# A DLRM tower in fp32: weights loaded in pieces, a one-row result, and a two-place buffer for ScalarE's products

### Which function is being tuned?

```python
e = jnp.stack([tbl_f[ids[:, f]] for f in range(39)], axis=1)   # 1024 x 39 x 16

xk, outs = e, []
for W in (f0, f1, f2):                       # each (fields * g) x 128
    z = jnp.einsum('bfd,bgd->bfgd', e, xk).reshape(b, f * g, d)
    xk = jnp.einsum('bpd,pm->bmd', z, W)     # 1024 x 128 x 16
    outs.append(xk)
z = jnp.sum(jnp.concatenate(outs, axis=1), axis=-1)            # 1024 x 384

h = jnp.concatenate([z, dense_ctx], axis=1)                    # 1024 x 400
h = jnp.maximum(h @ W_top1 + b_top1, 0.0)
h = jnp.maximum(h @ W_top2 + b_top2, 0.0)
y = h @ W_top3                                                 # 1024 x 1
```

### What does the change do?

Four things change. `w2` is loaded in 13 pieces of three fields, one behind each pair load of chunks 3 and 4 (seven pairs per chunk, the last pair of chunk 4 has none). The MLP's weights are loaded in 9 transfers, behind the seven pair loads of chunk 5. The result of the last tile is made as one row (`top3` is the stationary operand and `h2` moves), copied as 128 values of one partition and stored as one row. ScalarE's products of slots 2, 5 and 7 go in turn to two places of a new tile `later`; before it writes a place ScalarE waits until GpSimd has folded what was there. `prod` keeps only the first slot and the running sum; the tile in which `wl` lands at the start is `later` too.

```diff
+W2_PARTS = 13
+W2_WITH = (3, 4)
+TOP_WITH = 5
+LATER = 2
...
-        prod = sb("prod", [P, 2, 2, GF * NA * P])
+        prod = sb("prod", [P, 2, 2, GF * P])
+        later = sb("later", [P, LATER, 2, GF * P])
...
+        def later_at(q, a):
+            return ((NA - 1) * q + a - 1) % LATER
+
+        def folded(v):
+            return (NA + 1) * (v // (NA - 1)) + v % (NA - 1) + 1
...
+            def w2_part(v):
+                fs = slice(FIELDS // W2_PARTS * v, FIELDS // W2_PARTS * (v + 1))
+                sp.dma_start(w2[:, fs, :], t_w2[:, fs, :]).then_inc(s_w2, LAND)
+
+            def top_part(v):
+                if v == 0:
+                    sp.wait_ge(s_zeros, 1)
+                if v < 3:
+                    pieces = ((top1[:, v, :], t_top1[P * v:P * v + P, :]),)
+                elif v < 5:
+                    k = slice(2 * (v - 3), 2 * (v - 3) + 2)
+                    pieces = ((top2[:, k, :],
+                               t_top2.rearrange("(k p) n -> p k n", p=P)[:, k, :]),)
+                elif v == 5:
+                    pieces = ((top1c[0:CTX, :], t_top1[3 * P:3 * P + CTX, :]), (top3[:, :], t_top3))
+                else:
+                    pieces = ((b1[:, :], t_b1), (b2[:, :], t_b2))
+                for dst, src in pieces:
+                    sp.dma_start(dst, src).then_inc(s_top, LAND)
...
                     sp.dma_start(pairs[:, i, :], pair_of(n, i)).then_inc(s_pair[i], LAND)
+                    if n in W2_WITH and PAIRS * (n - W2_WITH[0]) + i < W2_PARTS:
+                        w2_part(PAIRS * (n - W2_WITH[0]) + i)
+                    if n == TOP_WITH:
+                        top_part(i)
...
-                if n == 2:
-                    sp.dma_start(w2[:, :, :], t_w2).then_inc(s_w2, LAND)
-                if n == 3:
-                    sp.wait_ge(s_zeros, 1)
-                    for dst, src in ((top1[:, :, :],
-                                      t_top1[0:3 * P, :].rearrange("(k p) n -> p k n", p=P)),
-                                     (top1c[0:CTX, :], t_top1[3 * P:3 * P + CTX, :]),
-                                     (top2[:, :, :], t_top2.rearrange("(k p) n -> p k n", p=P)),
-                                     (top3[:, :], t_top3), (b1[:, :], t_b1), (b2[:, :], t_b2)):
-                        sp.dma_start(dst, src).then_inc(s_top, LAND)
...
-                        nc.gpsimd.tensor_tensor(part[:, :, 0:wide], part[:, :, 0:wide],
-                                                part[:, :, a * wide:(a + 1) * wide], ALU.add
+                        nc.gpsimd.tensor_tensor(part, part, later[:, later_at(q, a), :, :], ALU.add
                                                 ).then_inc(s_fold, 1)
...
-                last_layer(t)
+                pe.wait_ge(s_h2, t)
+                for n in range(HID2 // P):
+                    mm = nc.tensor.matmul(ps_mlp[0:1, 0:P], top3[:, n:n + 1], h2[:, n, :],
+                                          start=(n == 0), stop=(n == HID2 // P - 1))
+                mm.then_inc(s_y_ps, 1)
...
+                a = ON_ACT.index(k)
+                if a > 0 and (NA - 1) * q + a - 1 >= LATER:
+                    act.wait_ge(s_fold, folded((NA - 1) * q + a - 1 - LATER))
+                to = later[:, later_at(q, a), :, :] if a else prod[:, q % 2, :, :]
...
-                        at = GF * ON_ACT.index(k) + n
-                        ins = nc.scalar.mul(prod[:, q % 2, i, P * at:P * at + P],
+                        ins = nc.scalar.mul(to[:, i, P * n:P * n + P],
...
-                    nc.scalar.copy(y[:, :], ps_mlp[:, 0:1]).then_inc(s_yo, 1)
+                    if t < TILES:
+                        to, src, dst = y[:, :], ps_mlp[:, 0:1], out_t[t - 1]
+                    else:
+                        to, src, dst = (y_row[:, :], ps_mlp[0:1, 0:P],
+                                        out_t[t - 1].rearrange("p o -> o p"))
+                    nc.scalar.copy(to, src).then_inc(s_yo, 1)
                     act.wait_ge(s_yo, t)
-                    act.dma_start(out_t[t - 1], y[:, :]).then_inc(s_out, LAND)
+                    act.dma_start(dst, to).then_inc(s_out, LAND)
```

More of the change, by code:

```diff
@@ L181, in build @@
         y = sb("y", [P, 1])
+        y_row = sb("y_row", [1, P])
         ps_ring = [bank(f"ps_ring{i}") for i in range(RING)]
@@ L304, in _ @@
             sp.dma_start(ws[:, :, :], t_wu).then_inc(s_w0, LAND)
-            sp.dma_start(prod[0:ROWS, 0, 0, 0:PAIRS * P],
+            sp.dma_start(later[0:ROWS, 0, :, :].rearrange("p a b -> p (a b)")[:, 0:PAIRS * P],
                          t_wl.rearrange("p i m -> p (i m)")).then_inc(s_w0, LAND)
@@ L345, in fold @@
                 part = prod[:, q % 2, :, :]
-                wide = GF * P
                 at = (NA + 1) * q
@@ L528, in _ @@
                         if t == 1 and SLOTS * c + u == L3_AT:
-                            pe.wait_ge(s_w2, LAND)
-                            pe.wait_ge(s_top, LAND * 6)
+                            pe.wait_ge(s_w2, LAND * W2_PARTS)
+                            pe.wait_ge(s_top, LAND * 9)
                         tail(t, SLOTS * c + u)
@@ L739, in _ @@
                                     ws[:, :, :].rearrange("p i m -> p (i m)"),
-                                    prod[0:ROWS, 0, 0, 0:PAIRS * P], ALU.add).then_inc(s_ws, 1)
+                                    later[0:ROWS, 0, :, :].rearrange("p a b -> p (a b)")[:, 0:PAIRS * P],
+                                    ALU.add).then_inc(s_ws, 1)
             for i in range(W1_PARTS):
```

### Where does the old version spend its time?

How to read it: one execution, slowest core, us unless ns; L and a number is a source line. 1 busy time by engine, 2 the same in 40 slices (tenths; PEclk the granted TensorE clock), 3 DMA queues, 4 the chain that set the end, 5 groups by cost and what they waited for, 6 DMA issues and landing times.

```text
span 1318.8 us, 19719 instructions
## 1 busy us (share of the span) xinstructions
PE 1267.8 (96%) x5616; PEld 972.8 (74%) x5616; DVE 1034.0 (78%) x3248; ACT 753.4 (57%) x2572; POOL 990.5 (75%) x708
## 2 busy tenths in 40 slices
PE   2988999999999999999999999999999999999996
PEld 2666777777777777887778777787777777777785
DVE  3789898678886888778886788867888688877781
ACT  1554666566655666456665566655665566655672
POOL 7889888678885888768886788876888678754562
PEclk9999999999999999999999999999999999999999
DMA  5543222123222422224222242212322133221000
GB/s 180 128 139 91 63 65 68 47 51 67 63 62 51 57 62 63 56 55 63 64 60 55 48 63 68 64 46 56 63 64 61 56 46 70 62 57 45 1 1 1
DMA packets 180448, 81.90 MB, mean 62 GB/s; under 512 B 139642, under 2 KB 149242, under 8 KB 180212
## 3 DMA queue, kind: packets, MB, share of 16 engines
q1 hardware_dynamic: 101742, 70.80, 21.3%
q10 hardware_dynamic: 68358, 7.29, 3.9%
q0 software_dynamic: 10240, 2.58, 2.4%
HBM read 74.12 MB, written 6.49 MB: 61 GB/s over the span
## 4 chain that ended last, share of the span: by engine, by line
PE 85%; DVE 9%; issue 2%; POOL 1%; DMA 1%; ACT 1%; ACTq 1%; SPq 0%; POOLq 0%; DVEq 0%
PE ps_ring L412 57%; PE ps_l L388 14%; DVE acc L721 7%; PE ps_mlp L432 5%; PE ps_ring L421 4%; PE ps_mlp L448 2%; PE ps_mlp L457 1%; POOL emb L332 1%; DVE x1l L693 1%; PE ps_mlp L497 1%; DVE sum_next L698 1%; ACT prod L580 1%; DMA emb<-in_table,rows_of 0%; PE ps_mlp L514 0%; ACTq L545 0%
## 5 line engine op out<-in xcount | busy, mean ns | idle before, releaser
L721 DVE SCALAR_TENSOR_TENSOR acc<-ps_ring,x0t,acc 128x128 f32<-128x128 f32 x2816 | 769.6, 343 | 184.1 <-PE ps_ring L412 184.1
L580 ACT ACTIVATE prod<-ps_ring,x0t 128x128 f32<-128x128 f32 x2048 | 556.1, 383 | 473.0 <-PE ps_ring L412 472.7
L353 POOL TENSOR_TENSOR prod<-prod 128x1024 f32<-128x1024 f32 x192 | 460.2, 2397 | 223.7 <-ACT prod L580 221.8
L412 PE MATMUL ps_ring<-wh,x1h 128*128 128x512 f32 (+1 forms) x1280 | 598.0, 467 | 15.8 <-DVE acc L721 9.7
L412 PE MATMUL ps_ring<-wl,x1h 128*128 128x512 f32 (+1 forms) x1280 | 499.6, 390 | 0.0
L412 PE MATMUL ps_ring<-wh,x1l 128*128 128x512 f32 (+1 forms) x1280 | 498.4, 389 | 0.0
L332 POOL DMA_INDIRECT emb<-in_table,rows_of x320 | 330.6, 1033 | 66.6 <-issue 38.6
L412 PEld LDWEIGHTS ps_ring<-wh,x1h 128*128 128x128 f32 x1280 | 241.7, 189 | 106.7 <-issue 37.4
L412 PEld LDWEIGHTS ps_ring<-wl,x1h 128*128 128x128 f32 x1280 | 242.1, 189 | 76.8 <-issue 34.2
L412 PEld LDWEIGHTS ps_ring<-wh,x1l 128*128 128x128 f32 x1280 | 241.1, 188 | 52.1
L388 PE MATMUL ps_l<-pairs,ws 117*128 117x512 f32 x448 | 228.5, 593 | 0.0
(11 more groups left out here) (42 smaller groups left out, 314.5 us busy)
## 6 DMA issues: line engine op xcount, KB each, us to landing
pairs<-x_dram SPq DMA_DIRECT2D x221, 234.0 KB
same<-x_dram SPq DMA_DIRECT2D x32, 234.0 KB
emb<-in_table,rows_of POOLq DMA_INDIRECT x320
xt_dram<-spread ACTq DMA_DIRECT2D x32, 80.0 KB
x0t<-xt_dram SPq DMA_DIRECT2D x32, 80.0 KB, 3.1
gram<-in_w SPq DMA_DIRECT2D x3, 832.0 KB, 7.7
w<-in_w SPq DMA_DIRECT2D x1, 2496.0 KB, 11.0
x_dram<-emb ACTq DMA_DIRECT2D x32, 72.0 KB, 2.7
```

The costliest lines, as they stand in the source:

```text
L353: nc.gpsimd.tensor_tensor(part[:, :, 0:wide], part[:, :, 0:wide], part[:, :, a * wide:(a + 1) * wide], ALU.add).then_inc(s_fold, 1)
L412: mm = nc.tensor.matmul(out, x[:, g % 2, P * s:P * s + P], w[:, cols], start=(m == 0), stop=(m == 2))
L580: ins = nc.scalar.mul(prod[:, q % 2, i, P * at:P * at + P], ring("y", j, i)[:, P * n:P * n + P], x0t[:, g % 3, f % 4, 2 * h + i, f // 4:f ...
L721: nc.vector.scalar_tensor_tensor(to, src, x0, to, ALU.mult, ALU.add).then_inc(s_acc, 1)
```

### How fast was the old version?

| | before |
|---|---|
| median of 3 runs | 1320.64 us |
| profiled execution | 1320.58 us |
| span of the profile | 1318.8 us |
| TensorE (PE) busy | 1267.8 us (96%) |
| VectorE (DVE) busy | 1034.0 us (78%) |
| GpSimd (POOL) busy | 990.5 us (75%) |
| ScalarE (ACT) busy | 753.4 us (57%) |
| granted TensorE clock, mean | 0.995 |

### What was expected?

The prediction took TensorE to bound the kernel, busy for 96% of the span. From 1320.64 us it took 3.5 us for the weight loads and 0.5 us for the store, giving 1316.6 us, range 1312.5 to 1320.5 us.

### Did it help?

New time over old: 0.996, so close to no change.

The kernel after the change takes 1314.94 us (median of 5 runs, 1313.57 to 1315.85) against 1319.96 us for the kernel before (median of 5, 1318.81 to 1321.01). The ratio is 0.996, with a 95% interval of 0.9945 to 0.9975: 5.0 us faster, 0.4%, where 4.0 us had been forecast.

A forecast was written before the change was run, and what follows sets the result against it.

The forecast's parts named there:

- The tail: After the last chain of 16 matmuls, some 9 us left; storing a row instead of 128 values gains 0.5 us net.
- The weight loads: First chunks: loading work held up behind big transfers; cutting up the loads returns two thirds of 5.3 us, 3.5 us.
- TensorE's 4.5 us for ScalarE: Between 60 and 300 us: a wait said to belong to the gathers of the start and to stay; no gain.
- ScalarE's new wait: ScalarE's later products wait for a fold two places back; GpSimd waits for ScalarE rather than the reverse, so nothing booked.
- The prediction's way to a slower time: First chunks: late GpSimd folds, ScalarE holding ring banks, pieces delaying pair loads; some 4 us beyond gains, 1324 us; slower 0.10.
- The one sound step: Whole kernel: TensorE is busy for 96% of the span, so gains come only in the first chunks and the tail.

### Why the prediction gave the right time for wrong reasons

**Main cause.** The kernel became 5.0 us faster because the program ends 1.5 us after its last store is issued, instead of 7.6 us: the end waits until that store has landed. Before, 128 partitions each wrote one 4-byte value, side by side into 512 B of the output; after, one partition writes these 512 B as one run. With the row store alone the kernel took 1314.74 us against 1320.64 us, all of the gain; with everything but the row store it took 1321.78 us, none of it.

**The tail: wrong by a factor of twelve.** The prediction said that some 9 us are left behind the last chain of matmuls, shared by two ReLUs, the last layer, the copy and the store, and gave the row store 0.5 us net, because a store of 72 KB elsewhere lands in 2.7 us. The term was priced from the wrong row. The ReLUs, the last layer and the copy end 1.5 us after the chain (1309.7 to 1311.2 us), which leaves 7.6 us for the store. The trace of the kernel before had the store's own price, in its DMA issues (count, KB each, us to landing), beside a store of more bytes in larger rows:

```profile
x_dram<-emb ACTq DMA_DIRECT2D x32, 6.0 KB, 2.4
...
out<-y ACTq DMA_DIRECT2D x8, 0.5 KB, 8.0
```

The eight column stores took 7.1 to 10.0 us; seven of them run under other work, the eighth ends the program. 96 rows of 64 B landed in 2.4 us, so a column of 128 values is not slow by its count of rows. A run of the kernel before that sent the last column to a scratch tensor, its 128 values 512 B apart, ended 1.8 us after the store's issue (one run), so the column is not slow by their 4 bytes either. In both cases the DMA engines were busy with the store for 0.3 us; the 6 us more come after its packets. The Trainium skill, "DMA: Bandwidth & Descriptors", Specifications, says that below 512 B a transfer engine does a read-modify-write. By that alone both columns should be alike; the measured 1.8 against 7.6 us show that it is not the size by itself, and the runs can't tell whether such read-modify-writes of the same bytes are what waits.

**The weight loads: wrong in kind.** The prediction took two pieces of "issue" of 2.86 and 2.66 us in the chain near 95 and 112 us for loading work held up by the transfer of `w2`, and booked 3.5 us for cutting it up. Three things in the traces speak against it. First, the date. The prediction had dated the loads from the program's order, near 80 to 115 us. The trace of the kernel before has the issue of `w2`, and of the first of the MLP's weights, which follow in one burst up to 114.4 us:

```profile
67.22 1.68 SPq L315 DMA_DIRECT2D w<-in_w  x1
...
110.15 1.01 SPq L323 DMA_DIRECT2D top<-in_top  x1
```

`w2` takes 11.0 us, so it had landed at about 78 us, before the first of the pieces; only the MLP's weights fall on the second. Second, both pieces are still there in the kernel after, 2.27 us at 94.78 us and 2.67 us at 111.63 us. On the second of them no load falls any more: the pieces of `w2`, of 3.2 us each, are issued at 106.44 and next at 125.25 us, and the MLP's weights at 161 to 185 us. Third, both pieces lie inside instructions of VectorE. In the timeline of the kernel before, VectorE's pair products and GpSimd's folds:

```profile
94.60 3.08 DVE L687 TENSOR_TENSOR pairs<-pairs,same 117x512 f32<-117x512 f32 x1
...
94.73 2.39 POOL L353 TENSOR_TENSOR prod<-prod 128x1024 f32<-128x1024 f32 x1
...
111.92 2.39 POOL L353 TENSOR_TENSOR prod<-prod 128x1024 f32<-128x1024 f32 x1
...
112.00 2.87 DVE L687 TENSOR_TENSOR pairs<-pairs,same 117x512 f32<-117x512 f32 x1
```

In the kernel after:

```profile
94.06 3.07 DVE L724 TENSOR_TENSOR pairs<-pairs,same 117x512 f32<-117x512 f32 x1
...
94.18 2.39 POOL L379 TENSOR_TENSOR prod<-prod,later 128x1024 f32<-128x1024 f32 x1
...
111.42 2.40 POOL L379 TENSOR_TENSOR prod<-prod,later 128x1024 f32<-128x1024 f32 x1
...
111.49 2.88 DVE L724 TENSOR_TENSOR pairs<-pairs,same 117x512 f32<-117x512 f32 x1
```

The same product takes 0.68 us when GpSimd adds nothing beside it. Of the pair products that the timeline of the kernel before lists singly, the 80 with at most 0.05 us of such an overlap all took 0.68 or 0.69 us, and the 130 with more took 1.10 us in the mean, up to 3.08 us. Chance gave one comparison with the same loads: in the run that only moved the last column, the MLP's weights were issued from 111.8 to 115.9 us, and the pair product at 112.97 us, which met only the last 0.6 us of a fold, took 1.19 us. The Trainium skill, "SBUF — State Buffer", Who interferes with whom, says that a `tensor_tensor` of VectorE with both inputs in SBUF contends with GpSimd's reads; the durations agree. No run took GpSimd's folds away, so this is read from the overlap and not tested. With the loads alone cut up, the kernel took 1320.82 us, a ratio of 0.9988 (0.9975 to 1.0001): at most 3.3 us, perhaps nothing; the 3.5 us lie just outside.

One wait that does fall on the load of `w2` the prediction put aside: TensorE's 4.5 us for ScalarE, which it laid to the gathers of the start and expected to stay. It ends at 77 us, while `w2` is on its way, and two of ScalarE's stores of gathered rows, begun at 70.40 us, took 4.12 us to issue, where the median of one is 0.42 us. With the row store alone and `w2` again in one transfer the wait did not occur, and yet the last layer 3 chain began at 1295.85 us, against 1295.63 us with it. So it came and went between executions and did not show in the start of the tail; whether `w2` caused it was not tested.

**The two-place buffer: a new wait, and no measured cost.** The prediction booked nothing for ScalarE's new wait, since GpSimd waits for ScalarE most of the time. That holds on average, but not in the first chunks. There, before 130 us, ScalarE waited 6.4 us in two waits for folds, and TensorE 1.2 us for ScalarE. In the profile with buffer and cut-up loads, but without the row store, such a wait is in the chain of waits, among its longest pieces (start us, us, what) GpSimd's fold and behind it ScalarE's products:

```profile
94.15 2.40 POOL prod L378
96.57 2.18 ACT later L607 x8
```

The prediction's way to a slower time, late folds that make ScalarE hold ring banks, is thus real, but its 4 us were not seen at the end. The last layer 3 chain began 0.65 us later after the change than before (1296.28 against 1295.63 us); in that other profile with the same buffer it began at 1295.03 us, earlier than before, so the 0.65 us can't be put down to the buffer. In time, buffer and cut-up loads together gave a ratio of 1.0005 (0.9995 to 1.0014): they cancel or do nothing; which, the runs don't settle.

**The sum.** 3.5 us for the loads and 0.5 us for the store were forecast, and 5.0 us measured. The total fits by chance: the first term was between nothing and 3.3 us, 1.6 us by the ratio, and the second near 6 us. The one sound step was that TensorE bounds the kernel, so that only the ends are left to win.

### What carries over to other kernels?

Subtract the engines' work from the stretch behind the last matmul: what remains is the last store's landing, and its own row in the DMA issues has the price. Where the last store writes many single values side by side, turn the result so that one partition writes a long run; swapping the operands of the last small matmul did it here at 0.1 us for the copy. Before a piece of "issue" in the chain is blamed on a transfer, look at when that transfer was issued and which engine's instruction the piece lies in.

### What did the runs show of the hardware?

- A store of 128 values of 4 B lands in 7.1 to 10.0 us when they are neighbours in memory (eight stores of the kernel before), and in 1.4 us when they lie 512 B apart (one store); with the same 512 B as one row the program ends 1.5 us after the issue.
- In both columns the DMA engines show packets for 0.3 us only; the rest of the adjacent column's time, over 6 us, shows on no engine.
- A product of VectorE with two SBUF inputs takes 0.68 us alone and up to 3.08 us beside a GpSimd addition of 2.39 us. All of it counts as busy; behind its first 0.14 us the chain of waits of the kernel before shows it as "issue", 0.46 us at 107.40 us, where it took 0.68 us, and 2.86 us at 94.74 us, where it took 3.08 us.
